# An attention-and-experts kernel: one chunk product placed between the turning of x and its projection, and the gate's softmax by half groups

**Profiler page.** The page is one execution under the profiler, slowest core; times in us unless marked ns, Lnnn a source line. Parts: engine busy times, 40 slices in busy tenths (PEclk is TensorE's granted clock), DMA queues, the critical chain, the costliest instruction groups (busy, mean ns, idle before and its releaser), DMA issues. The chain is left out here.

```text
span 2547.2 us, 31842 instructions
## 1 busy us (share of the span) xinstructions
PE 2480.6 (97%) x11384; PEld 1852.8 (73%) x11384; DVE 1280.6 (50%) x2347; ACT 720.0 (28%) x1147; POOL 809.1 (32%) x830
## 2 busy tenths in 40 slices
PE   7999999999999999999998999999999999999997
PEld 5454555454545454677888889899999899999987
DVE  2244654636546455555434454464544555545554
ACT  0211221122221222322213333343433434334333
POOL 1211122203131303120033444454544545345343
PEclk9999999999999999999999999999999999999999
DMA  4101010111111111122355555565555656455453
GB/s 162 48 25 50 25 67 17 42 42 48 36 33 50 42 42 66 67 100 94 121 159 153 180 175 182 157 191 167 187 160 165 199 172 196 145 171 187 150 176 110
DMA packets 141616, 290.58 MB, mean 114 GB/s; under 512 B 25574, under 2 KB 33766, under 8 KB 140512
## 3 DMA queue, kind: packets, MB, share of 16 engines
q1 hardware_dynamic: 97216, 181.91, 22.0%
q0 software_dynamic: 44320, 107.64, 13.4%
HBM read 233.54 MB, written 77.10 MB: 122 GB/s over the span
## 5 line engine op out<-in xcount | busy, mean ns | idle before, releaser
L59 PE MATMUL ps_exp<-xeT_hi,ew_hi 128*128 x1472 | 495.9, 337 | 0.0
L61 PE MATMUL ps_exp<-xeT_hi,ew_lo 128*128 x1472 | 485.7, 330 | 0.0
L60 PE MATMUL ps_exp<-xeT_lo,ew_hi 128*128 x1472 | 485.1, 330 | 0.0
L1460 POOL DMA_INDIRECT out<-yo,slots x160 | 220.1, 1376 | 277.9 <-DVE yo L1611 242.6
L61 PEld LDWEIGHTS ps_exp<-xeT_hi,ew_lo 128*128 128x128 f32 x1472 | 276.9, 188 | 10.1
L60 PEld LDWEIGHTS ps_exp<-xeT_lo,ew_hi 128*128 128x128 f32 x1472 | 277.6, 189 | 9.1
L59 PEld LDWEIGHTS ps_exp<-xeT_hi,ew_hi 128*128 128x128 f32 x1472 | 277.2, 188 | 8.9
L1594 DVE TENSOR_TENSOR gate_e<-ps_exp,sil_e 128x320 f32<-128x320 f32 (+3 forms) x184 | 99.3, 539 | 326.1 <-ACT sil_e L1560 326.1
L950 PE MATMUL ps_att<-V,probsT 128*128 128x512 f32 x544 | 248.7, 597 | 5.8 <-ACT probsT L1037 5.2
L312 POOL DMA_INDIRECT xe<-xn,slots x165 | 161.4, 978 | 268.3 <-PE ps_exp L1470 194.6
L931 PE MATMUL ps_att<-xnT,QM 128*128 128x512 f32 (+3 forms) x640 | 244.6, 529 | 0.0
(11 more groups left out here) (192 smaller groups left out, 3699.8 us busy)
## 6 DMA issues: line engine op xcount, KB each, us to landing
w_raw<-in_L_ffn_w SPq DMA_DIRECT2D x98, 1024.0 KB, 5.4
XN<-in_x SPq DMA_DIRECT2D x8, 1024.0 KB, 5.7
T<-in_x SPq DMA_DIRECT2D x16, 512.0 KB, 3.6
x<-A SPq DMA_DIRECT2D x16, 512.0 KB, 2.8
xn<-H SPq DMA_DIRECT2D x16, 512.0 KB, 2.9
xn2T<-T SPq DMA_DIRECT2D x16, 512.0 KB, 3.2
xT<-xn2T SPq DMA_DIRECT2D x8, 1024.0 KB, 10.5
x1t<-x SPq DMA_DIRECT2D x8, 1024.0 KB, 6.3
```

Source lines behind the costliest of these rows:

```text
L59: pe.matmul(out, lhsT[0], rhs[0], start=start, stop=False)
L60: pe.matmul(out, lhsT[0], rhs[1], start=False, stop=False)
L61: return pe.matmul(out, lhsT[1], rhs[0], start=False, stop=stop)
L1460: pool.indirect_dma_start(out=out, out_offset=bass.IndirectOffsetOnAxis(ap=slots[:, e, t, 0:1], axis=0), in_=yo[:, t, :], in_offset=None, ...
```

**Old kernel.**

| what | value |
|---|---|
| time, median of 3 | 2545.91 us (2545.13 to 2547.14) |
| profiled execution, its own time | 2548.89 us |
| its span | 2547.2 us |
| TensorE (PE) busy | 2480.6 us, 97% |
| VectorE (DVE) busy | 1280.6 us, 50% |
| ScalarE (ACT) busy | 720.0 us, 28% |
| GpSimd (POOL) busy | 809.1 us, 32% |
| mean granted TensorE clock | 0.991 |

**Task.**

```python
a = _attention(inputs, inputs, inputs, Wq, Wk, Wv, causal=True) + inputs
h = _layer_norm(a, gamma, beta)
c = _attention(h, context, context, Wcq, Wck, Wcv, causal=False) + h
h = _layer_norm(c, gamma, beta)
f = jax.nn.relu(jnp.einsum('bse,ed->bsd', h, W1) + b1)
out = jax.nn.relu(_layer_norm(f + h, gamma, beta))
...
logits = xf @ wg.T                       # xf: layer norm of x + out; 32 logits for a token
scores = jax.nn.softmax(logits, axis=-1)
# top 4 of 8 groups of experts, top 4 experts in them, a capacity of 640 slots an expert
# y = sum of the chosen experts' outputs, z = shared expert's output
```

**Patch.** Two things change. First, in the fixed order: where a group's list ends with a product chunk whose number j is above 0, that last chunk is taken off and put behind the next group's step x, ahead of its steps q. This happens at the starts of groups 2, 3, 4, 6 and 7 (at group 1 and group 5 the last product has j = 0). Second, the maximum of the logits and their exponentials are made for each half of a group as soon as its own logits are there, not once for the whole group; the waits that hang on it are split by halves too, and the model that places the small steps is told so.

```diff
@@ attention_order
         if s % G == 0 and waiting is not None:
             order += products(waiting)
             waiting = None
-        order += [("x", s)] + [("q", s, c) for c in range(C)] + [("v", s, t) for t in range(GT)]
+
+        late = [order.pop()] if order and order[-1][0] == "p" and order[-1][2] else []
+        order += [("x", s)] + late + [("q", s, c) for c in range(C)] + [("v", s, t) for t in range(GT)]
@@ HALF_STEPS, GROUP_STEPS
-    ("turn3b", "pe", 0.45, 0.7), ("logits", "pe", 1.8, 0)]
+    ("turn3b", "pe", 0.45, 0.7), ("logits", "pe", 1.8, 0), ("lmax", "dve", 0.5, 0.7)]
 GROUP_STEPS = [
-    ("lmax", "dve", 0.5, 1.2), ("groups", "dve", 2.5, 0), ("keep", "dve", 2.0, 0), ("choose", "dve", 2.5, 0),
+    ("groups", "dve", 2.5, 0), ("keep", "dve", 2.0, 0), ("choose", "dve", 2.5, 0),
@@ token_places, ready
             if g:
-                needs.append(("logits", g - 1, h))
+                needs.append(("lmax", g - 1, h))
         if i == 0 and h == 2:
-            needs += [("logits", g, 0), ("logits", g, 1)]
+            needs += [("lmax", g, 0), ("lmax", g, 1)]
...
-        if name == "turn1a" and g:
-            needs.append(("lmax", g - 1, 2))
-            if h == 1:
-                needs.append(("place", g - 1, 2))
+        if name == "turn1a" and g and h == 1:
+            needs.append(("place", g - 1, 2))
+        if name == "lmax" and g:
+            needs.append(("groups", g - 1, 2))
@@ TensorE, token
                     if n == 0 and i == 0 and g:
-                        pe.wait_ge(s["lexped"], g)
+                        pe.wait_ge(s["lexped"][h], g)
...
-                    mm.then_inc(s["logits_made"], 1)
+                    mm.then_inc(s["logits_made"][h], 1)
@@ ScalarE, token
-                    act.wait_ge(s["lmax_ready"], g + 1)
-                    for t in range(GT):
-                        last = act.activation(m["lexp"][:, t, :], ps[:, TK + t // 2, t % 2 * E:(t % 2 + 1) * E], ACT.Exp,
+                    act.wait_ge(s["lmax_ready"][h], g + 1)
+                    for i in range(2):
+                        t = 2 * h + i
+                        last = act.activation(m["lexp"][:, t, :], bank[:, i * E:(i + 1) * E], ACT.Exp,
                                               bias=m["lmax"][:, t:t + 1], scale=1.0,
                                               accum_out=m["lsum"][:, t:t + 1])
-                    last.then_inc(s["lexped"], 1)
+                    last.then_inc(s["lexped"][h], 1)
@@ VectorE, token
-                    dve.wait_ge(s["logits_made"], 2 * g + 2)
-                    lg = ps[:, TK:TK + 2, 0:2 * E].rearrange("p u (t e) -> p u t e", e=E)
-                    link(dve.tensor_reduce(m["lmax"][:].rearrange("p (u t) -> p u t", u=2), lg, AX.X, ALU.max))
-                    dve.tensor_scalar(m["lmax"][:], m["lmax"][:], -1.0, None, ALU.mult).then_inc(s["lmax_ready"], 1)
+                    dve.wait_ge(s["logits_made"][h], g + 1)
+                    link(dve.tensor_reduce(m["lmax"][:, half], bank[:, 0:2 * E].rearrange("p (t e) -> p t e", e=E),
+                                           AX.X, ALU.max))
+                    dve.tensor_scalar(m["lmax"][:, half], m["lmax"][:, half], -1.0, None, ALU.mult
+                                      ).then_inc(s["lmax_ready"][h], 1)
                 elif name == "groups":
 
-                    dve.wait_ge(s["lexped"], g + 1)
+                    both(dve, "lexped", g + 1)
```

More of the change, by code:

```diff
@@ L750, in attend_and_tokens @@
                  "q_made q_copied v_made v_copied scored max_linked max_ready exped p_turned p_copied pv_used "
-                 "rinv_ready a_ready linked stats_made eps_added logits_made "
-                 "lmax_ready lexped hot_made counted tri_zero tri_made iotas_made "
+                 "rinv_ready a_ready linked stats_made eps_added "
+                 "hot_made counted tri_zero tri_made iotas_made "
                  "bits_made ranks_read slots_ready scattered").split()
         half_names = ("var_ready rstd_ready h_ready turned T_copied cscored cmax_ready cexped cturned cp_copied c_made "
-                      "c_copied f_made f_copied x1_ready xn2_ready x1_stored xn_stored xnT_stored x_again").split()
+                      "c_copied f_made f_copied x1_ready xn2_ready logits_made lmax_ready lexped x1_stored xn_stored xnT_stored x_again").split()
         s = {n: sem(n + "_a") for n in names}
```

**Estimate beforehand.** TensorE, busy 97% of the span, was taken as the bound, with only its idle time in attention to save: 2545.9 - 8.1 = 2537.8 us, then 0.7 us off the gain for placing, giving 2538.5 us, range 2534.5 to 2543.

**Effect.**

| | before | after |
|---|---|---|
| time, median | 2545.52 us (4 runs, 2541.68 to 2547.14) | 2529.92 us (4 runs, 2527.52 to 2530.02) |
| profiled execution, own time / span | 2548.89 / 2547.2 us | 2527.52 / 2525.8 us |
| PE busy, instructions | 2480.6 us, 11384 | 2471.7 us, 11384 |
| PE idle (span less busy) | 66.6 us | 54.1 us |
| mean granted TensorE clock of the profiled run | 0.991 | 0.994 |

The two profiled executions lie 21.4 us apart, more than the medians: the one of before was slower than its median and the one of after faster.

What follows compares the result with a forecast made beforehand.

Steps and rivals of the forecast that it cites:

- the moved chunk: At groups 2, 4, 6 and 7 a product chunk covers the 2.02 us hole before the projection: 8.1 us saved.
- 1.5 forecast: At group 2, turning x begins about 2.7 us earlier; a margin of about 1.5 us stays for its inputs.
- the term for the placing: All small steps are placed anew, which can open or close a wait of a few us: 0.7 us off the gain.
- the halves: Halving the logits' maximum adds small VectorE and ScalarE instructions and lets the next group's first turning start sooner; given no gain.
- the clock: No clock term was given; TensorE's work was said to stay the same, and only its idle time could be saved.
- The opposite case: New placing puts steps with late inputs before TensorE: two or three 4 us waits, near 2549 us; slower 0.04.

**Why the gain was twice the forecast.**

**The main cause is the one forecast, the moved chunk: alone it gave 11.7 of the 17 us.** At the starts of groups 2, 4, 6 and 7 TensorE waited 2.02 us for ScalarE's copy of the turned x. The moved product chunk now covers that copy, and TensorE's waits before the projection went from 14.1 us in seven places to 6.0 us in three: 8.1 us, as the prediction summed it (4 x 2.02). That idle time was sized right; what the move gave beyond it is taken up below. The chunks of 2.74 us and more were long enough, the turning of x found its norm ready with 1.46 us to spare (1.5 forecast), and at group 3 nothing was gained, because a dense-layer product stood there already.

**The failed step is the term for the placing: the prediction said that all small steps are placed anew, which can open or close waits, and took 0.7 us off the gain for it.** With the halves and the new placing alone, in the old chunk order, the kernel took 2540.37 us, a gain of 5.9 us (3.3 to 8.4). With the same code by halves and each small step left at its old place the ratio was 1.0000 (0.9991 to 1.0009). So the halves do nothing by themselves, as forecast, and the placing gave nearly 6 us where a small loss was entered. One of the waits that it removed is that of 3.97 us of a dense-layer product late in attention, in the kernel before:

```profile
1012.13 1.90 ACT L452 CAST x_hi_s<-xT 128x2048 fp32r<-128x2048 f32 x1 [4.34 <-DMA xT<-xn2T]
...
1014.06 2.29 DVE L456 TENSOR_TENSOR x_lo_s<-xT,x_hi_s 128x2048 fp32r<-128x2048 f32 x1 [3.87 <-ACT x_hi_s L452]
1016.27 0.68 DVE L1204 TENSOR_TENSOR A<-ps_att,b_sb 128x512 f32<-128x512 f32 x1
...
1017.10 6.21 PE L998 MATMUL ps_att<-W_sb,T 128*128 128x512 f32 x8 [3.97 <-DVE A L1204]
```

VectorE works in its fixed order. It stood 3.87 us behind a conversion that itself waited for a load, then split that tile for 2.29 us, and only then emptied the bank that the next dense-layer product needed. In the kernel after, the last dense-layer product ends at 993.6 us, and VectorE splits these tiles from 1005.6 to 1010.0 us only, so nothing of it stands in the way. This wait and one of 3.2 us ahead of a product of V are gone from the kernel after, and both stay in every run that keeps the old places. They are not the whole account: the placing also opened smaller waits, and with the placing alone idle time over the whole span fell from 66.6 to 64.7 us, by 1.9 us. The rest of its 5.9 us goes with the clock (mean 0.9935 against 0.9918): the removed wait of about 4 us was followed by slow records in all five traces that had it, for 1.5 to 2.9 us each time. That this is all of the rest is not shown.

**The second failed step is the clock, a term that the sum did not have: it counted idle time, and took TensorE's work as costing the same before and after.** The kernel before and after have the same 11384 matmul records, yet busy time fell from 2480.6 to 2471.7 us. In the traces of the kernel before, of the one after and of three variants that kept holes, the projection ran at 1.2 GHz for a while behind 10 of the 22 holes of 2.02 us at groups 1 to 7 (eight records in 5.40 us, not 3.70, or sixteen in 8.83 us, not 7.13), and behind the wait of about 4 us ahead of the dense layer eight records took 5.2 to 6.6 us, against 3.70, in all five kernels that had it. With the holes filled, by useful or useless work, none did. Over the timed runs the mean granted clock went from 0.9919 before (39 runs) to 0.9938 after (4 runs). An estimate from that, with all of the time scaling with the clock, is 0.0019 x 2545 = 4.8 us at most.

**How the parts add up.** The moved chunk alone, every small step kept in place, gave a ratio of 0.9954, -11.7 us (-16 to -7.6). The placing gave -5.9 us. Their sum of -17.6 us agrees with the measured -17 us. Timed runs that had the same granted clock tell the idle time from the clock; these are their mean times in us (number of runs):

| granted clock of the run | 0.992 | 0.993 | 0.994 |
|---|---|---|---|
| before | 2547.0 (19) | 2544.7 (4) | 2542.2 (3) |
| placing and halves alone | 2544.2 (2) | 2542.9 (2) | 2540.2 (5) |
| moved chunk alone | 2536.7 (2) | | 2531.8 (2) |
| both | | 2530.0 (1) | 2529.1 (3) |
| two useless matmuls in each hole | 2547.6 (3) | 2547.1 (4) | 2545.2 (3) |

At a clock of 0.994 the placing is worth 2.0 us, the moved chunk 10.4 and both 13.1, where the traces have 1.9, 7.0 and 12.5 us less idle time. What is missing to 5.9, 11.7 and 17 us, some 1 to 4 us, goes with the clock, whose mean rose by 0.0017, 0.0012 and 0.0019. Within the kernel before, too, runs at 0.994 are 4.8 us shorter than at 0.992. The clock is given in steps of 0.001, some 2.5 us, and the rows are few, so this division is rough.

Filling the holes of the kernel before with useless matmuls was meant to show the clock's part by itself. Two matmuls at each group start raised the mean clock to 0.9932, but the ratio was 0.9999 (0.999 to 1.0008). They cost 1.7 us at group 3, which has no hole, so some 2 us (-0.3 to 4.2) are left for the clock, and that is not clear of noise. Four matmuls cost 13 us by the trace and 6.6 us by the timed runs, with a mean clock of 0.9943: there about 6 us came back. The new placing was timed only together with the halves; with the moved chunk it is also another placing than without, and only the sum of the two parts was measured.

**The opposite case** that the prediction named, new waits of 4 us each from the placing, did not come: the longest new one is 1.9 us.

**What to carry to other kernels.**

When a change makes a program place other steps anew, the placing is a change of its own: freeze it and time the edit alone, and price the placing by the long waits of the trace before that it may dissolve. An in-order engine that waits for a load blocks whatever stands behind it, also the emptying of a bank for an engine far from that load. Where TensorE bounds, read the records behind each hole as well as the hole, and compare timed runs of equal granted clock before giving a gain to a wait. When useless work is put in to test a hole, look in the trace for places where there is no hole: there it costs its full time, and a small gain hides behind it.

**What the hardware showed unexpectedly.**

- Idle stretches of TensorE as short as 2.02 us, in an engine busy nearly all the time before them, were followed by records at 1.2 GHz in 10 of 22 cases. Between equal holes of one kernel it is not fixed which: those at 536 and 704 us of the kernel before were followed by it, the one at 599 us was not.
- The spread between runs of one kernel goes with the clock: 39 runs of the kernel before reach from 2541.9 to 2551.9 us, with mean granted clocks from 0.994 to 0.990.
- A float32 matmul of 128x512 on a full array is two records and held TensorE for 0.86 us (3.43 us for four), twice the 0.43 us of a single record.
